# Decoder layer: Down table turned during the climb, semaphores for drains, another loop boundary on TensorE

## The edit

Three things are changed.

- The load of the Down table and its turning (64 transposes by TensorE in 16 portions, each copied out by ScalarE) move from the third stage into the second. The load is issued once VectorE has made the table of entries (`tables_done`), when the tiles `cost`, `is_left` and `entry`, which now share memory with the Down table and its turned copy, are no longer read. The second coefficient buffer (`gelh[1]`) takes the place of the raw Down table later. The third stage begins with its own first groups: four portions of the first hidden product stand before the scores of group 1, whose banks differ, and ScalarE's gates stand elsewhere among the first Gelus.
- In VectorE's loop of the second stage the two drains of each batch are gone. The aggregation waits for a semaphore of the statistics, the shift for one of the reciprocal, and the order becomes reciprocal, statistics, shift, channel statistics, aggregation.
- TensorE's loop of the third stage has the same order of work, but its rounds begin with the scores and output of a group and end with the spreading of the next, so that the back edge lies between spreading (with its hidden products) and scores, where it lay between output and spreading.

```diff
@@ -75,6 +75,10 @@
 
         x2_tile = sb("x2_tile", [P, 2, 2, C])
+        DN = NK * NK // P * C
+        shared = sb("shared", [P, 2 * DN])
+        dnT = shared[:, 0:DN].rearrange("p (k j e) -> p k j e", k=CC, e=P)
+        dn = shared[:, DN:].rearrange("p (j c) -> p j c", c=C)
 
...
@@ -554,11 +561,11 @@
                 return st.enter_context(nc.sbuf_tensor(name, shape, dt))
 
-            cost = sw("cost", [P, RG * T])
+            cost = shared[:, 0 * RG * T:1 * RG * T]
             acc = sw("acc", [P, (RG + 1) * W])
             best = sw("best", [P, RG * T])
-            is_left = sw("is_left", [P, RG * T])
-            entry = sw("entry", [P, RG * T])
+            is_left = shared[:, 1 * RG * T:2 * RG * T]
+            entry = shared[:, 2 * RG * T:3 * RG * T]
             picked = sw("picked", [P, 2, T])
...
@@ -604,6 +613,12 @@
                     sp.dma_start(one(x2b, b), x2_sb[:, par]).then_inc(x2_out[par], 16)
 
+                sp.wait_ge(tables_done, 1)
+                for i in range(4):
+                    some = slice(8 * i, 8 * (i + 1))
+                    for b in range(2):
+                        sp.dma_start(dn[P // 2 * b:P // 2 * (b + 1), some, :], by_parity[b][:, some, 0:C])\
+                            .then_inc(dn_in[i], 16)
                 pipeline(sp, [(load, 0), (store, 3)], 6)
@@ -648,6 +663,9 @@
                     kc = act.activation(keymap[:, i // 2, (i % 2) * 512:(i % 2 + 1) * 512], ps_key[i][:, :], ACT.Copy)
                 kc.then_inc(keymap_done, 1)
+                for q in range(NK // 4):
+                    act.wait_ge(dnT_mm, q + 1)
+                    act.activation(dnT[:, :, 2 * q:2 * q + 2, :], ps_dn[q % 2], ACT.Copy).then_inc(dnT_ready, 1)
                 act.wait_ge(bounds_mm, 1)
@@ -680,6 +698,16 @@
                                        wq_rows[:, g, c * P:(c + 1) * P], keysT[:, g, :], start=True, stop=True)
                 mm.then_inc(keymap_mm, 1)
+                pe.wait_ge(keymap_done, 1)
+                for q in range(NK // 4):
+                    if q % 4 == 0:
+                        pe.wait_ge(dn_in[q // 4], 32)
+                    if q >= 2:
+                        pe.wait_ge(dnT_ready, q - 1)
+                    for k in range(CC):
+                        for c in range(2):
+                            mm = pe.transpose(ps_dn[q % 2][:, k, c, :], dn[:, 2 * q + c, k * P:(k + 1) * P], ident[:, :])
+                    mm.then_inc(dnT_mm, 1)
                 pe.wait_ge(path_done, 1)
...
@@ -752,7 +779,8 @@
                 dve.drain()
                 dve.tensor_copy(best3[:, :, 0:1], entry3[:, :, 0:1])
-                dve.tensor_tensor(best3[:, :, 1:T], entry3[:, :, 1:T], entry3[:, :, 0:T - 1], ALU.subtract)
+                dve.tensor_tensor(best3[:, :, 1:T], entry3[:, :, 1:T], entry3[:, :, 0:T - 1], ALU.subtract)\
+                    .then_inc(tables_done, 1)
 
@@ -780,18 +808,23 @@
                     dve.wait_ge(warp_mm, b + 1)
                     for t in range(NT):
-                        dve.bn_stats(out=st2[:, lane % 2, t, :], in_=ps_warp[lane][:, t, :])
+                        last = dve.bn_stats(out=st2[:, lane % 2, t, :], in_=ps_warp[lane][:, t, :])
+                    last.then_inc(stats2_done, 1)
 
                 def aggr(b, par):
+                    dve.wait_ge(stats2_done, b + 1)
+                    rest(dve, dve_rests)
                     for t in range(NT):
                         last = dve.bn_aggr(out=mv2[:, par, t, :], in_=st2[:, par, t, :])
                     last.then_inc(var2_ready, 1)
 
                 def recip(b, par):
                     dve.wait_ge(std2_ready, b + 1)
-                    dve.reciprocal(rs2[:, par, :], sd2[:, par, :])
+                    dve.reciprocal(rs2[:, par, :], sd2[:, par, :]).then_inc(rs2_done, 1)
 
                 def shift(b, par):
+                    dve.wait_ge(rs2_done, b + 1)
+                    rest(dve, dve_rests)
                     dve.scalar_tensor_tensor(out=nb2[:, par, :], in0=mv2[:, par, :, 0], scalar=-1.0,
@@ -804,10 +837,7 @@
                     last.then_inc(bn_done, 1)
 
-                def settle():
-                    dve.drain()
-                pipeline(dve, [(recip, 3), (settle, None), (shift, 3), (chan_stats, 5),
-                               (stats, 2, 4), (settle, None), (aggr, 2)], 8, unroll=4)
+                pipeline(dve, [(recip, 3), (stats, 2, 4), (shift, 3), (chan_stats, 5), (aggr, 2)], 8, unroll=4)
                 dve.drain()
...
@@ -891,7 +918,9 @@
             def scores_of(g, a):
 
-                return ps_score1[a] if isinstance(g, int) and g == 1 else ps_score[a]
+                if isinstance(g, int) and g < 2 and g != a:
+                    return ps_score01 if a else ps_score10
+                return ps_score[0] if isinstance(g, int) and g == 1 else ps_score[a]
 
...
@@ -1001,7 +1026,7 @@
 
                     pe.wait_ge(x2T_ready, g + 1)
-                    if q < 2:
+                    if q < 2 and later(g, 2):
                         pe.wait_ge(scores_read, 2 * g + 2)
...
@@ -1043,33 +1068,26 @@
                     for lo in range(NK):
                         for c in range(2):
-                            mm = pe.matmul(ps_out[c], gelh[half(c), par, lo, :], up[half(c), lo, :],
+                            mm = pe.matmul(ps_out[c], gelh[par][half(c), lo, :], up[half(c), lo, :],
                                            start=(lo == 0), stop=(lo == NK - 1))
                     mm.then_inc(out_mm, 1)
 
                 turn(0, 0)
                 score(0, 0)
                 score(0, 1)
-                for q in range(NQ):
-                    if q % 4 == 0:
-                        pe.wait_ge(dn_in[q // 4], 32)
-                    if q >= 2:
-                        pe.wait_ge(dnT_ready, q - 1)
-                    for k in range(CC):
-                        for c in range(2):
-                            mm = pe.transpose(ps_dn[q % 2][:, k, c, :], dn[:, 2 * q + c, k * P:(k + 1) * P], ident[:, :])
-                    mm.then_inc(dnT_mm, 1)
                 turn(1, 1)
-                pe.wait_ge(dnT_ready, NQ)
+                for q in range(4):
+                    hidden(0, 0, q)
                 score(1, 0)
+                pe.wait_ge(scores_read, 1)
                 score(1, 1)
-                for q in range(NQ):
+                for q in range(4, NQ):
                     hidden(0, 0, q)
-                    if q == 7:
+                    if q == 8:
                         turn_vals(0)
                 pe.wait_ge(up_in, 32)
 
-                def step(g, par):
+                def first(g, par):
                     for n in range(NA):
@@ -1079,11 +1097,25 @@
                             hidden(g + 1, 1 - par, 2 * n)
                             hidden(g + 1, 1 - par, 2 * n + 1)
+
+                def second(g, par):
                     if within(g, 2):
                         score(g + 2, 0)
                         score(g + 2, 1)
                     output(g, par)
-                groups(pe, step)
+
+                first(0, 0)
+                second(0, 0)
+                first(1, 1)
+                with loop(pe, 0, GROUPS // 2 - 2) as j:
+                    for par in range(2):
+                        g = 2 * j + (1 + par)
+                        second(g, 1 - par)
+                        first(g + 1, par)
+                for g in range(GROUPS - 3, GROUPS - 1):
+                    second(g, g % 2)
+                    first(g + 1, (g + 1) % 2)
+                second(GROUPS - 1, 1)
 
...
@@ -1131,18 +1163,16 @@
                 norm_in(0)
                 raw_in(0, 0)
-                for q in range(NQ):
-                    act.wait_ge(dnT_mm, q + 1)
-                    act.activation(dnT[:, :, 2 * q:2 * q + 2, :], ps_dn[q % 2], ACT.Copy).then_inc(dnT_ready, 1)
                 norm_in(1)
                 raw_in(1, 1)
-                gates(0, 0)
                 for q in range(NQ):
-                    if q == 3:
+                    if q == 4:
+                        gates(0, 0)
+                    if q == 6:
                         gates(0, 1)
-                    if q == 8:
+                    if q == 9:
                         vals_cols(0, 0)
-                    if q == 10:
+                    if q == 14:
                         gates(1, 0)
...
```

More of the change, by code:

```diff
@@ L117, in decoder_layer @@
         table_init = sem("table_init")
+        tables_done = sem("tables_done")
         path_done = sem("path_done")
@@ L125, in decoder_layer @@
         shift2_ready = sem("shift2_ready")
+        rs2_done = sem("rs2_done")
+        stats2_done = sem("stats2_done")
         var2_ready = sem("var2_ready")
@@ L583, in decoder_layer @@
             acc3 = acc[:, :].rearrange("p (r w) -> p r w", w=W)
+            ps_dn = [bank[5 + i][:, :].rearrange("p (k c e) -> p k c e", k=CC, c=2) for i in range(2)]
+            by_parity = table_d[0:NK * NK].rearrange("(h j b) w -> b h j w", b=2, j=NK // 2)
```

(20 more changed lines are left out.)

## The computation

```python
def reference(x, ctx_1024, ...):                      # x 32 x 256 x 256, ctx 32 x 77 x 256
    x = _layernorm(x + attention(x))                  # first stage
    x = _layernorm(x + align(ctx_1024, x))            # DTW path by distances, context rows added where it passes
    x = _layernorm(x + ffn(x))                        # third stage

def ffn(inputs):                                      # NH, NK, K = 8, 64, 8
    xn = batchnorm(inputs)
    q = (xn @ w_q.T)...                               # two halves of each query
    sim = jnp.einsum('pbnhd,hkpd->pbnhk', q, keys_p)
    scores, idx = jax.lax.top_k(sim, K)
    sc, pk = jax.lax.top_k(scores[0][..., :, None] + scores[1][..., None, :], K)
    indices = ...                                     # 8 experts of 4096 for each head and token
    hmid = jnp.einsum('bnd,bnhkd->bnhk', inputs, down[indices])
    hmid = jax.nn.sigmoid(sc) * jax.nn.gelu(hmid)
    return jnp.einsum('bnhk,bnhkd->bnd', hmid, up[indices])
```

## Baseline

| | before |
|---|---|
| time, median of 3 (range) | 2923.82 us (2923.55 to 2925.82) |
| profiled execution, time | 2923.92 us |
| profiled execution, span | 2922.2 us |
| TensorE busy | 2651.2 us (91%) |
| VectorE busy | 2224.8 us (76%) |
| ScalarE busy | 735.7 us (25%) |
| GpSimd busy | 877.5 us (30%) |
| mean granted clock of TensorE | 0.956 of full speed |

### Profiler output for the unedited kernel

The page is one execution under the profiler, slowest core; times in us unless marked ns, Lnnn a source line. Parts: engine busy times, 40 slices in busy tenths (PEclk is TensorE's granted clock), DMA queues, the critical chain, the costliest instruction groups (busy, mean ns, idle before and its releaser), DMA issues.

```text
span 2922.2 us, 104466 instructions
## 1 busy us (share of the span) xinstructions
PE 2651.2 (91%) x43108; PEld 2293.0 (78%) x43108; DVE 2224.8 (76%) x7508; ACT 735.7 (25%) x1273; POOL 877.5 (30%) x700
## 2 busy tenths in 40 slices
PE   6961057999999999999999999999999999999996
PEld 5851045888888888888888888888888888888895
DVE  5668977877777777777777777777777777777744
ACT  4740024422222222222222222222222222222210
POOL 1330064233333233323332333233333333333332
PEclk9985579999999999999999999999999999999997
DMA  5550037700000000000000000000000000000000
GB/s 174 174 165 22 0 110 187 120 13 13 12 8 13 12 11 13 13 14 13 14 13 14 13 14 13 14 13 14 13 14 13 14 13 13 14 13 14 10 10 12
DMA packets 84639, 99.52 MB, mean 34 GB/s; under 512 B 6189, under 2 KB 74702, under 8 KB 84046
## 3 DMA queue, kind: packets, MB, share of 16 engines
q1 hardware_dynamic: 84190, 92.94, 11.5%
HBM read 65.13 MB, written 27.79 MB: 32 GB/s over the span
## 4 chain that ended last, share of the span: by engine, by line
PE 80%; DVE 1%; issue 1%; DMA 1%; SPq 0%; ACT 0%; DVEq 0%; POOL 0%; ACTq 0%; POOLq 0%
PE bank L1012 32%; PE bank L1046 31%; PE bank L1030 10%; PE bank L983 7%; DMA gelh<-in_table 1%; PE bank L998 1%; PE bank L970 0%; DVE hot L1224 0%; SPq L927 0%; DVE gelh L1236 0%; PE bank L1060 0%; ACT L1124 0%; POOL hot L949 0%; DVEq L1245 0%; ACT gelh L1124 0%
## 5 line engine op out<-in xcount | busy, mean ns | idle before, releaser
L949 POOL TENSOR_TENSOR hot<-hot,valsT 128x512 f32<-128x512 f32 x512 | 732.8, 1450 | 1671.4 <-DVE hot L1224 1671.4
L1012 PE MATMUL bank<-x2T,dnT 128*64 128x128 f32 x16384 | 952.6, 274 | 4.2 <-issue 3.0
L1012 PEld LDWEIGHTS bank<-x2T,dnT 128*64 128x64 f32 x16384 | 891.1, 137 | 26.1 <-issue 11.5
L1046 PE MATMUL bank<-up,gelh 64*128 64x256 f32 x8192 | 894.6, 377 | 1.5 <-DVE gelh L1236 1.5
L1046 PEld LDWEIGHTS bank<-up,gelh 64*128 64x128 f32 x8192 | 791.4, 187 | 114.9 <-issue 22.9
L1224 DVE TENSOR_TENSOR hot<-places,valsT 128x1024 f32<-128x1024 f32 x512 | 652.4, 1315 | 0.2 <-issue 0.2
L1236 DVE TENSOR_TENSOR gelh<-bank,gelh 128x512 f32<-128x512 f32 x512 | 329.7, 686 | 336.2 <-PE bank L1030 335.5
L1124 ACT ACTIVATE gelh<-bank 128x512 f32<-128x512 f32 x512 | 299.4, 598 | 605.6 <-PE bank L1012 604.9
L1030 PE MATMUL bank<-hot 64*64 64x64 f32 x16384 | 306.4, 223 | 26.9 <-POOL hot L949 16.1
L1030 PEld LDWEIGHTS bank<-hot 64*64 64x64 f32 x16384 | 269.3, 136 | 77.4 <-issue 77.4
L1176 DVE MAX8 top<-bank 128x8 f32<-128x64 f32 x1024 | 140.9, 216 | 129.1 <-PE bank L983 120.6
(11 more groups left out here) (143 smaller groups left out, 1964.9 us busy)
## 6 DMA issues: line engine op xcount, KB each, us to landing
x_scratch<-x_sb SPq DMA_DIRECT2D x64, 256.0 KB, 2.1
xT_sb<-in_xT SPq DMA_DIRECT2D x32, 256.0 KB, 2.9
x_sb<-in_x SPq DMA_DIRECT2D x32, 256.0 KB, 2.9
x_again<-x_scratch SPq DMA_DIRECT2D x32, 256.0 KB, 2.8
x_tile<-x_scratch SPq DMA_DIRECT2D x32, 256.0 KB, 3.7
up<-in_table SPq DMA_DIRECT2D x2, 4096.0 KB, 44.9
yo<-x_scratch SPq DMA_DIRECT2D x32, 256.0 KB, 2.8
out_y<-yo SPq DMA_DIRECT2D x32, 256.0 KB, 2.0
```

What stands on the lines that cost most here:

```text
L949: pool.tensor_tensor(lo, lo, valsT[:, par, 2, TQ * q:TQ * (q + 1), None].to_broadcast([P, TQ, NK]), ALU.mult).then_inc(gated_ready, 1)
L1012: mm = pe.matmul(ps_h[q % 2][half(c), i, :], dnT[:, k, lo // 2, half(lo % 2)], x2T[:, par, k, c, :], start=(k == 0), stop=(k == CC - 1))
L1046: mm = pe.matmul(ps_out[c], gelh[half(c), par, lo, :], up[half(c), lo, :], start=(lo == 0), stop=(lo == NK - 1))
```

## A guess before measuring

TensorE was taken to bound the third stage, VectorE the table and climb, GpSimd the second stage's loop. Second stage 0.5, third stage's start 3.5 and loop 11 make 15 us off 2923.8: 2909 us, range 2903 to 2917.

## Timing with the edit

Change in run time: -0.3%.

The changed kernel takes 2916.18 us (median of 9 runs, 2914.68 to 2917.5) against 2925.72 us of the kernel before, run beside it (9 runs, 2922.61 to 2928.51): a ratio of 0.997 with a 95% interval of 0.9961 to 0.9978. That is 9.5 us less.

What follows compares the result with a forecast made beforehand.

Steps and rivals of the forecast that it cites:

- the third stage's start: Start of third stage: TensorE reaches its first spreading some 15 us sooner, then stands about 11 us behind VectorE; gain 4.4 us.
- the second stage: Second stage's loop: GpSimd busy 28.23 of 30 us, so taking drains from VectorE brings perhaps 0.5 us at the loop's end.
- The loop's term: TensorE's third-stage loop: 13 back edges cost 1.03 us each, 13.4 us; the new boundary before scores regains 11 us.
- The return of the clock: Start of third stage: a clock that has to rise again takes perhaps 1 us off the 4.4 us gain.
- The Down table's turning under the climb: Second stage: the Down table's load and turning run while TensorE, ScalarE and DMA queues idle, done before the climb ends.
- The feared lengthening of the second stage's loop: Second stage: new order adds 0.3 us in each of 32 batches; with 1.5 us back edges, about 2939 us; slower 0.04.

## Looking back

### Why the prediction was right, and where it was off

The forecast was 2909 us, 15 us less; the kernel took 2916.18, 9.5 us less, 0.8 us inside the slow end of the forecast's range. The direction held, and so did the reading of the third stage's start and of the second stage. The loop's term was mis-sized, by an argument that failed, and it makes up most of what is missing.

**The main cause of the gain is the loop boundary of TensorE.** With the new boundary alone, put into the kernel before, the time falls from 2925.75 to 2919.28 us, 6.5 us of the whole change's 9.5; with the old boundary put back into the changed kernel it rises to 2923.11 us. In the profiles an iteration of two groups takes 148.01 us instead of 148.42, which makes 5.3 us over 13 back edges, and group 30, right behind the loop, takes 0.8 to 0.9 us less.

**The step that failed: how much of the back edges' cost the new boundary regains.** The forecast took 11 of 13.4 us as regained; the back edges gave 5.3. It was argued that the scores behind the new back edge, 7 us for 16 matmuls, give the instruction supply time to catch up. The old gap, behind 34 matmuls of spreading, did go. But another came directly at the branch: in all 13 back edges TensorE stands idle ahead of the first scores, for example 0.64 us before those at 965.32 us, and the scores then take 7.13 instead of 7.06 us. No work behind the branch can hide a gap that lies ahead of it. By the theory that the runs were made to test, the work already queued in front hides it. In front of the new boundary stand hidden products of 57 ns a matmul (3.65 us for 64). In front of a boundary between scores and output stand 441 ns a matmul (7.06 us for 16), and with the changed kernel's loop closed there, the same order of work otherwise, the gap vanished: 147.39 us an iteration, 2909.36 us in all. The Trainium skill, Advanced Engine Details and Errata, section Engine Queue Depths, gives TensorE a queue of 64 instructions and calls that complicated with tiling; the spreadings and hidden products here work in tiles of 64*64 and 128*64. As an estimate by that page, 32 matmuls with their weight loads cover 1.8 us of hidden products, 3.5 us of outputs, or all 7.06 us of scores. The trace agrees in this: the gap comes at once behind hidden products, and never behind scores. The old boundary did not lack queued work in front, outputs of 109 ns a matmul: its gap came only after 34 matmuls of spreading at 17 ns each, the shortest of all here. That such short matmuls outrun the supply behind a branch fits the rows, but was not tested by itself. Nor was it tested whether the gap at the third boundary vanished by the scores in front alone, or also by the outputs behind.

**The start of the third stage was right in its mechanism.** The forecast was that TensorE would reach its first spreading about 15 us sooner, but then wait for VectorE and keep only 4.4 us. It gained 15.7 us up to the first spreading and kept 4.2 us at the second, since four routings of VectorE stand ahead of the first coefficient product: TensorE stood for 10.18 us, until that product ended at 559.96 us. VectorE's part of the 4.2 is 3.8 us. The return of the clock cost 1.73 us instead of 1, at a granted clock of 0.63 of full speed, so mostly at the lower level of 1.2 GHz, after a pause of 10 us. In the three other kernels with the same start it cost 1.63, 1.68 and 2.80 us. That left 2.4 us where 3.5 were forecast (4.4 less 1, which is 3.4). The changed kernel with the old boundary, which keeps this part, came out 2.6 us under the kernel before; no run had this part alone.

**The second stage was rightly given next to nothing.** The forecast allowed 0.5 us for taking VectorE's drains away. GpSimd's masks set the pace at 2.67 us a batch, busy 28.23 of 30 us before and after, while VectorE fell from 22.60 to 20.69. The 0.5 us did not come; the third stage began 0.5 us later, and with the drains put back the kernel took 2914.05 us, 2.1 less. The Down table's turning under the climb was hidden in full, as forecast.

**The end gave back 0.7 us that no term had.** In group 30 a pause of 2.74 us of VectorE, which comes with the semaphores, made TensorE wait 0.95 us; the 0.8 us saved there at the old loop's end nearly cover it. The last 0.5 us lie in a last output of 30.43 instead of 29.76 us, whose cause is open. The feared lengthening of the second stage's loop, 0.3 us in each of 32 batches by the new order, did not come about: the whole stage ended only 0.5 us later.

### What to carry to other kernels

Close a loop behind the longest instructions of its body, and not ahead of its shortest: here the one boundary with scores in front and outputs behind left no gap, while a gap stood at the branch behind short hidden products, and a later one among the short spreadings. The same order of work cost 1.03, 0.62 or 0 us a back edge, by the boundary alone. And where a load and its turning are taken off one engine's path, count the next engine's chain from the same start: of 15.7 us gained on TensorE, VectorE's chain left 4.2, and the clock, lowered after the pause, took 1.7 of those.

### What the runs showed of the hardware

- A back edge of TensorE has no set price: 1.03 us behind outputs and ahead of spreading, 0.50 to 0.62 us (means of three kernels) behind hidden products and ahead of scores, none behind scores and ahead of outputs.
- Behind the old back edge the gap came only after 34 matmuls, in the kernel before and in the changed one with that boundary put back, at all 13 back edges of each.
- A change in VectorE's program of the second stage brought a pause of 2.7 to 3.0 us, with no wait behind it, into its program of the third stage, over 2,300 us later. It came in each of the three kernels with that change and in none of the others, and cost TensorE about 1 us. The Trainium skill, Runtime: NRT & Kernel Launch, section Instruction fetch mechanics, says that instructions are fetched in blocks and that a taken branch to a place outside the window forces a fetch. The pause stands behind the loop, in a stretch without a taken branch, so only the first could bear on it. A pause that shifts with a program's length would fit fetching in blocks, but no run here shows a fetch.
